# First index columns fetched on their own, and an earlier residual and store for the last tiles of layer one

## What was changed

The sources of the first eight chunks are fetched a second time by SyncE, as one DMA that writes element (c, p) to partition p, column c of a new small tile. The gathers of these eight chunks wait for this DMA alone and take their indices from it; the ninth and later ones wait for `idx0` as before. In layer one, for tiles 45 to 49, VectorE does a tile's residual right behind the one-hot of the tile two further on, ahead of the units of the tile two further on, and ScalarE waits for it and issues the store ahead of its part of these units. For all other tiles both stay behind the units.

```diff
+NFIRST = 8
+LAST_UNITS = TILES - 5
...
+        idx_first = sb("idx_first", [P, NFIRST], I32)
...
         @block.sync
...
+            sp.dma_start(idx_first[:, :], src[0:NFIRST * P].rearrange("(c p) -> p c", p=P)).then_inc(s_ifirst, 16)
             for landed in (s_e_src, s_e_dst, s_e_rel):
                 sp.wait_ge(landed, 48)
             load_x(0)
...
-            g.wait_ge(s_idx0, 2)
+            g.wait_ge(s_ifirst, 16)
             for c in range(R):
+                if c == NFIRST:
+                    g.wait_ge(s_idx0, 2)
                 if c not in ROW_CHUNKS:
-                    gather(0, c, x, idx0)
+                    gather(0, c, x, idx_first if c < NFIRST else idx0)
...
         @block.scalar
...
+                        if L == 0 and t >= LAST_UNITS:
+                            a.wait_ge(s_new, k + 1)
+                            store_rows(a, H[1], Hs[:, t * D:(t + 1) * D], t, stored(t))
                         if L == 0 and t + 2 < TILES:
                             units(units_of(t + 2))
...
+                        elif L == 0 and t >= LAST_UNITS:
+                            continue
                         elif L < LAYERS:
                             a.wait_ge(s_new, k + 1)
                             store_rows(a, H[L + 1], Hs[:, t * D:(t + 1) * D], t, stored(t))
...
         @block.vector
...
+                        if L == 0 and t >= LAST_UNITS:
+                            dve_new(v, k, t)
                         if L == 0 and t + 2 < TILES:
                             units(units_of(t + 2))
+                        if L == 0 and t >= LAST_UNITS:
+                            continue
                         if L < LAYERS - 1:
                             dve_new(v, k, t)
```

More of the change, by code:

```diff
@@ L323, in gnn @@
         s_end = sem("s_end")
+        s_ifirst = sem("s_ifirst")
         s_lin = sem("s_lin")
```

## What the kernel has to compute

```python
h = jnp.maximum(_layernorm(x), 0.0)
# x + _L0_gnn_ref(h, ...), with src, dst = edge_index
h = h.at[0].set(mask_embed)
for i in range(3):
    agg = segment_sum(h[src], dst, num_segments=N) / deg
    z = agg @ Wl[i] + b[i] + h @ Wr[i]
    z = (z - rmean[i]) * rsqrt(rvar[i] + EPS) * gamma[i] + beta[i]
    if i != 2:
        z = relu(z)
    h = z + h
# then x + _L1_gnn_ref(relu(layernorm(x)), src, dst, edge_type_2, ...)
S = feat[src]
msgs = edge_nn(S, W_rel[rel], b_rel[rel])     # two products with relu
agg = segment_sum(msgs, dst, num_segments=n_nodes)
# gates from agg, a cell, and three dense layers
```

## Baseline

| what | before |
|---|---|
| time, median of 3 runs (lowest to highest) | 3876.04 us (3874.64 to 3876.76) |
| the profiled execution's own time | 3876.35 us |
| span of the profiled execution | 3874.5 us |
| POOL busy | 2900.0 us (75%) |
| PE busy | 3021.4 us (78%) |
| DVE busy | 1369.8 us (35%) |
| ACT busy | 888.5 us (23%) |

### One profiled run, no edit

One profiled execution on the slowest core, in us unless ns is written; L12 is line 12 of the kernel. 1 busy time (PEld: TensorE's weight loads), 2 busy tenths in 40 slices (PEclk: granted clock), 3 DMA queues, 4 the chain that ended last, 5 costly groups with the idle time before them and its releaser, 6 DMA issues.

```text
span 3874.5 us, 60346 instructions
## 1 busy us (share of the span) xinstructions
PE 3021.4 (78%) x12911; PEld 2252.4 (58%) x12911; DVE 1369.8 (35%) x3866; ACT 888.5 (23%) x2117; POOL 2900.0 (75%) x3076
## 2 busy tenths in 40 slices
PE   4677676666877777777788889889988778788777
PEld 3455565555555555555556666666666556566665
DVE  7787777777211111111122222222222222222221
ACT  4665555555000000000011111111111111111111
POOL 6777777777777777777777777777777777777775
PEclk7888888888878888888899999999998998988898
DMA  7444444444434444343444444444443444343343
GB/s 195 115 116 115 115 115 115 117 114 115 127 115 115 115 115 115 114 115 115 118 121 129 128 129 128 129 128 130 128 127 114 115 115 115 114 115 115 115 115 93
DMA packets 217211, 464.60 MB, mean 120 GB/s; under 512 B 67150, under 2 KB 112168, under 8 KB 216854
## 3 DMA queue, kind: packets, MB, share of 16 engines
q0 software_dynamic: 146880, 401.28, 36.2%
q10 hardware_dynamic: 44032, 41.56, 3.6%
q1 hardware_dynamic: 25942, 17.85, 1.9%
HBM read 428.42 MB, written 32.00 MB: 119 GB/s over the span
## 4 chain that ended last, share of the span: by engine, by line
POOL 73%; issue 24%; PE 2%; DMA 1%; ACT 0%; DVE 0%; ACTq 0%; POOLq 0%; DVEq 0%
POOL ring L668 73%; PE ps L1330 1%; DMA ring<-h_dram,idx 0%; PE pC L444 0%; PE pD L453 0%; DMA ring<-msg_dram,idx 0%; PE pB L429 0%; PE pD L454 0%; PE pB L462 0%; DMA onehot<-in_dst_dram 0%; DMA ring<-in_x_dram,idx 0%; ACT scr L516 0%; DMA msg_dram<-scr 0%; PE pD L469 0%; PE pC L462 0%
## 5 line engine op out<-in xcount | busy, mean ns | idle before, releaser
L1330 PE MATMUL ps<-ring,onehot 128*125 x7200 | 2053.5, 427 | 524.9 <-DMA ring<-h_dram,idx 286.1
L1330 PEld LDWEIGHTS ps<-ring,onehot 128*125 128x125 f32 x7200 | 1390.4, 207 | 1016.9 <-issue 828.8
L668 POOL DMA_INDIRECT ring<-h_dram,idx x1472 | 1391.7, 945 | 448.7 <-issue 448.1
L668 POOL DMA_INDIRECT ring<-in_x_dram,idx x765 | 725.2, 948 | 242.3 <-issue 232.9
L668 POOL DMA_INDIRECT ring<-msg_dram,idx x736 | 698.2, 949 | 226.7 <-issue 223.7
L1004 DVE SCALAR_TENSOR_TENSOR onehot<-dstf,bound,pI 128x2250 f32<-128x2250 f32 x200 | 511.6, 2558 | 40.6 <-issue 40.6
L485 ACT COPY tT<-pA 128x500 f32<-128x500 f32 (+1 forms) x200 | 104.0, 520 | 1507.1 <-PE pA L422 1506.1
L774 ACT ACTIVATE ring<-ring,usc 128x256 f32<-128x256 f32 x782 | 401.9, 588 | 30.4 <-DVE usc L1043 30.3
L540 DVE TENSOR_SCALAR aggn<-ps,rdeg 125x256 f32<-125x256 f32 x150 | 72.6, 484 | 863.3 <-PE ps L1330 861.6
L1022 DVE BATCH_NORM_STATS2 ust<-ring 128x6 f32<-128x256 f32 x782 | 282.3, 413 | 162.2 <-DMA ring<-in_x_dram,idx 138.4
L422 PE MATMUL pA<-ident,aggn 125*128 125x125 f32 x400 | 94.2, 324 | 269.6 <-DVE aggn L540 268.9
(11 more groups left out here) (170 smaller groups left out, 2182.6 us busy)
## 6 DMA issues: line engine op xcount, KB each, us to landing
ring<-h_dram SPq DMA_DIRECT2D x4352, 1.0 KB
ring<-in_x_dram SPq DMA_DIRECT2D x2176, 1.0 KB
ring<-msg_dram SPq DMA_DIRECT2D x2176, 1.0 KB
ring<-h_dram,idx POOLq DMA_INDIRECT x1472, 2.8
ring<-in_x_dram,idx POOLq DMA_INDIRECT x765, 2.8
ring<-msg_dram,idx POOLq DMA_INDIRECT x736, 2.8
h_dram<-Hs ACTq DMA_DIRECT2D x100, 112.0 KB
msg_dram<-scr ACTq DMA_DIRECT2D x50, 224.0 KB
```

Source lines behind the costliest of these rows:

```text
L668: g.indirect_dma_start(ring[:, at:at + D], None, table, bass.IndirectOffsetOnAxis(idx[:, c:c + 1], 0))\
L1330: i = pe.matmul(ps[q][0:TN, 0:n], onehot[:, q, j, :], ring[:, bass.ds(offs[j], n)], start=(j == 0 and (L == 0 or t >= HEADS)), stop=(j == ...
```

## On the chip

Run time stayed within half a per cent, down by 0.27%.

The changed kernel took 3864.80 us (median of 10 runs, 3863.90 to 3866.63) against 3875.61 us of the kernel before on the same chip: 10.8 us less, ratio 0.9973 with a 95% interval of 0.9965 to 0.9981. It is faster, by 0.27%; the forecast was 3868.6 us and its range ended at 3866.0 us. The span of the profiled execution fell from 3874.5 to 3863.4 us.

A forecast was written before the change was run, and what follows sets the result against it. The prediction took the kernel to be bound by POOL, which issues nearly three thousand gathers back to back. It summed 5 + 2.4 = 7.4 us off 3876.0, so 3868.6 us, range 3866.0 to 3873.5 us.

The forecast's parts named there:

- the two waits add up and reach the end: POOL's waits for first indices (9.4 us) and layer one's stores (7.6 us): what is taken from either reaches the end whole.
- When the column fetch lands: At the kernel's start: the fetch lands between 6 and 9 us, which gives 4 to 6.5 us, 5 likeliest.
- What the fetch costs the edge tables: At the start: even if the fetch delays the tables by some 3 us, the ninth gather, near 18 us, finds its table ready.
- the strongest way to slower: At the start: small pieces crowd the edge tables, fetch and tables land 4 us later, 3880 us; chance of slower 0.03.
- The layer's end: End of layer one: tile 47's residual, moved ahead, runs at about 972.8 us and the next gathers begin 2.4 us earlier.
- VectorE's and TensorE's delay behind the residuals: Layer one's end: units of tiles 47 to 49 start about 4 us later; VectorE catches up, tile 49's delay hits TensorE alone.
- only two long waits: Over the whole kernel: POOL waits for others only twice at length, 9.4 us for first indices, 7.6 us for layer one's stores.

## Afterwards

### Why the direction was right and the size was not

**The main cause.** The kernel is a chain of 3060 gathers on POOL, one every 1.25 us, and the change took 8.2 us from POOL's wait for the first indices (9.4 to 1.2 us) and 3.3 us from its wait for layer one's stores (7.6 to 4.3 us). With the column fetch alone the kernel took 7.0 us less, with the early residual and store alone 3.7 us less (an interval that just touches no change), together 10.8 us less. With a fetch of 32 columns, whose landing starts POOL 4.2 us later, 4.9 us of the gain were lost.

**That the two waits add up and reach the end: right.** The second pass started 11.4 us earlier and the kernel took 10.8 us less. POOL's start carries the time because in the first pass it never waits for a free ring slot: between two of its gathers it idles 0.30 to 0.32 us, before and after the change.

**When the column fetch lands: forecast too late, and this is the step that failed.** The forecast set the landing between 6 and 9 us, giving 4 to 6.5 us, 5 likeliest. The load landed at 4.40 us and the first gather started at 4.67 us (4.63, 5.01 and 5.17 us in three other runs with eight columns), worth 8.2 us. No working stood behind 6 to 9 us; the one landing that the forecast named was that of the contiguous source table, there by 7.25 us. That time is counted from the span's start, and the table's last piece was issued late. Two rows of the kernel before, the last issue for the source table and the first use of the destinations:

```profile
3.57 0.24 ACTq L727 DMA_DIRECT2D onehot<-in_src_dram  x1
...
7.63 0.63 DVE L894 CAST onehot<-onehot 128x896 f32<-128x896 int32 x1 [7.63 <-DMA onehot<-in_dst_dram]
```

From this last issue at 3.57 us to ScalarE's cast at 7.25 us are 3.7 us. The column fetch is issued at 0.74 us, and from there to the first gather are 3.9 us (up to 4.4 us in other runs), in spite of its 1024 pieces. Counted from the issue the two are alike; read from the span's start, the table's time stands 2.8 us too late for a load that is issued first.

Two sizes show what the pieces add. On one chip the load took 3.99 us from issue to landing with 1024 pieces and 8.17 us with 4096, that is 4.2 us for 3072 pieces, 1.4 us per 1024. By a straight line through these two points, an estimate, some 2.6 us do not depend on the number of pieces; no run separates what of this belongs to the load itself and what to the edge tables moved beside it. The Trainium skill, page "DMA: Bandwidth & Descriptors", section "Rules for kernel authors", says that a strided last dimension becomes one descriptor per element. The page of the profile agrees, with 26982 packets on the queue that carries the load against 25942 before, 1040 more for 1024 elements; with 32 columns there were 30054, 4112 more for 4096 elements. The Trainium skill, same page, section "Anatomy of one DMA", gives a fixed cost of about 2.0 us for DMAs that GpSimd issues. The 2.6 us estimated here are of a SyncE load, and larger.

**What the fetch costs the edge tables: overestimated, on the safe side.** Some 3 us were allowed. The destinations' cast began at 7.85 us with the change and at 7.88 to 8.41 us in three other runs with eight columns; without the column fetch it began at 7.63 us before, and at 7.27 us in the run with the early residual and store alone. So eight columns cost the tables 0.2 to 1.1 us, and the ninth gather found its table ready with 2.5 us to spare. With 32 columns the cast began at 10.08 and 10.15 us, 2.4 to 2.9 us later. So the strongest way to slower, small pieces crowding out the tables, was not met at eight columns.

**The layer's end: mechanism right, 2.4 us forecast, 3.3 us measured.** The forecast moved tile 47's residual, the last that the next pass waits for, from behind the units to the end of its product. From the residual's start to the first gather of the next pass it takes 3.23 to 3.27 us in every kernel, so all depends on when the residual starts. Of the 0.9 us beyond the forecast, 0.32 us come from tile 46: VectorE takes up the sum of tile 47 that much sooner when tile 46's residual is out of its way. The forecast had only tile 47. The remaining 0.6 us come from TensorE, which needed 7.00 us from setting in again to the end of tile 47's product before the change, and 6.40 us with it; the work is the same, and the clock differs. In both traces the granted clock is 0.50 when TensorE sets in again after 6.93 and 7.54 us without a product, and it rises sooner with the change. The rows below give a stretch, its length, the busy time of PE, PEld, DVE, ACT and POOL with their instructions, the granted clock, and the DMA engines' share and GB/s. The kernel before, whose TensorE set in again at 965.78 us:

```profile
969.20:970.00 0.80, 0.80 (x3) 0.67 (x2) 0.77 (x6) 0.08 (x1) 0.49 (x2) 0.50 0.40 128
970.00:971.00 1.00, 1.00 (x5) 0.79 (x4) 0.90 (x7) 0.54 (x3) 0.89 (x1) 0.77 0.46 131
```

The changed kernel, whose TensorE set in again at 957.39 us:

```profile
960.10:960.70 0.60, 0.60 (x3) 0.50 (x2) 0.05 (x1) 0.00 (x0) 0.30 (x2) 0.50 0.30 116
960.70:961.50 0.80, 0.80 (x5) 0.61 (x5) 0.00 (x0) 0.00 (x0) 0.80 (x1) 0.91 0.46 143
```

The clock leaves 0.50 (1.2 GHz) for 1.00 (2.4 GHz) more than 4.2 us after TensorE sets in before the change, and soon after 3.3 us with it. The runs do not tie this to the change: between taking up tile 47's sum and its residual, the five runs that move tiles 45 to 49 needed 8.13, 8.19, 8.30, 8.79 and 9.33 us, and the wait for the stores was 4.2, 4.3, 4.4, 4.9 and 5.4 us in the same order. The first two are executions of the changed kernel, the last two of that with 32 columns, 0.5 us apart. In the slowest the granted clock was still 0.50 when TensorE had been at work for 5.6 us. What sets the moment of the rise is not shown. The Trainium skill, page "TensorE: Matmul & The Clock Gate", Part 1, says that the number of matmuls that run at the lower level differs between runs of one kernel. The two executions with 32 columns agree. So the second part took between 2.2 and 3.4 us off the wait, as the clock fell out, and 0.6 us of the 3.3 us are luck as far as the runs show: an estimate with the clock of the execution before is 2.4 + 0.3 = 2.7 us.

**VectorE's and TensorE's delay behind the residuals: rightly held to be harmless.** VectorE now idles 3.4 us for tile 46's product and 3.7 us for tile 47's. The first is made up before tile 47's sum comes, which is taken up no later than before. The second is not quite: tile 49's residual follows the last gather by 26.4 us (989.22 against 962.81 us) in place of 25.6 us, and no gather of the second pass waits for it.

**Left open.** The forecast counted only two long waits. There is a third, for the messages' stores around the start of the last pass (2.7 us before, 0.5 us after, 3.2 us in two pieces with the fetch alone), and it differs between runs, as does the time from the last gather's end to the kernel's end (22.2 us before, 24.9 us after). In the changed kernel's profiled execution the one gained 2.2 us and the other lost 2.7 us. No run isolates them, and the sum of the two parts needs neither.

### What to carry to other kernels

When one engine issues the same kind of DMA back to back for the whole kernel, list its few long waits: here what was taken from them reached the end nearly whole (11.5 us of waits, 10.8 us of time), though VectorE idled more for it, as it had slack to catch up. A small head of a table that unblocks such an engine can be worth a second, badly shaped load, but only a small one: with 32 columns in place of eight, half of the gain (4.9 of 9.3 us on that chip) was gone. And a consumer that starts at a given time shows when its last input was there, not how long a load takes: to foretell another load's landing, count from the issue of the last piece (3.57 us here), not from the span's start.

### What the runs showed of the hardware that was not expected

A load of 1024 separate four-byte pieces, issued by SyncE while 1.2 MB of edge tables were on the way from ScalarE's queue, landed 3.6 to 4.2 us after its issue, and 4096 pieces after 8.2 to 8.6 us: on either of two chips 1.4 to 1.7 us per 1024 pieces. In the other direction, 1024 pieces held the tables up by 0.2 to 1.1 us, and 4096 pieces by 2.4 to 2.9 us.

TensorE's clock moved a wait that is made of DMAs: the hand-over between two passes lasted from 4.2 to 5.4 us in five runs that had the same order of work there, as the granted clock rose earlier or later after TensorE had set in again.
